# Decoder layer: contexts split by GpSimd in three pieces between VectorE's steps, two contexts transposed by DMA, key-value products of two batches in turn

**Profile.** How to read it: one execution, slowest core, us unless ns; L and a number is a source line. 1 busy time by engine, 2 the same in 40 slices (tenths; PEclk the granted TensorE clock), 3 DMA queues, 4 the chain that set the end, 5 groups by cost and what they waited for, 6 DMA issues and landing times.

```text
span 444.0 us, 7554 instructions
## 1 busy us (share of the span) xinstructions
PE 415.6 (94%) x2812; PEld 246.1 (55%) x2812; DVE 346.5 (78%) x641; ACT 276.9 (62%) x362; POOL 63.9 (14%) x60
## 2 busy tenths in 40 slices
PE   7999999798999998998999999999998999999991
PEld 4698644344455454444555456555685666666651
DVE  4598769999999889899899998979768655444334
ACT  4446749978968749858859788767534222333333
POOL 3251620600060050060050010000211000000000
PEclk9999999899999999999999999999999999999997
DMA  8952326899999999999999999999999999999421
GB/s 252 378 132 71 87 71 116 157 176 207 217 208 186 182 184 191 216 191 196 223 192 189 160 211 191 199 156 190 188 259 226 244 260 247 246 270 251 68 48 43
DMA packets 234765, 83.03 MB, mean 187 GB/s; under 512 B 194472, under 2 KB 234216, under 8 KB 234472
## 3 DMA queue, kind: packets, MB, share of 16 engines
q1 hardware_dynamic: 234490, 82.31, 91.5%
q10 hardware_dynamic: 238, 0.23, 0.1%
HBM read 33.83 MB, written 0.46 MB: 77 GB/s over the span
## 4 chain that ended last, share of the span: by engine, by line
PE 58%; DVE 26%; DMA 8%; ACT 3%; issue 3%; SPq 1%; DVEq 0%; ACTq 0%
DVE ra L1531 11%; PE ps L846 10%; DVE ra L1506 9%; DMA ra<-ra 7%; PE ps L1091 6%; PE ps L1050 5%; PE ps L1019 4%; PE ps L803 4%; PE ps L805 3%; PE ps L804 3%; PE ps L1077 3%; PE ps L858 3%; PE ps L773 2%; PE ps L896 2%; PE ps L736 2%
## 5 line engine op out<-in xcount | busy, mean ns | idle before, releaser
L1531 DVE SCALAR_TENSOR_TENSOR ra<-ra,rr 128x1500 f16<-128x1500 f32 x56 | 104.8, 1871 | 7.3 <-DMA ra<-ra 5.5
L846 PE MATMUL ps<-ra,c 128*128 128x448 f16 x504 | 103.2, 352 | 2.8 <-DVE oT L1539 2.4
L1230 ACT ACTIVATE ra<-ra,nm 128x1500 f32<-128x1500 f32 x56 | 86.5, 1545 | 26.5 <-DVE nm L1506 26.5
L1506 DVE CUSTOM_DVE_ANT_0 ra<-ps,rb 128x1500 f32<-128x1500 f32 x56 | 96.3, 1720 | 6.5 <-PE ps L805 4.7
L1239 ACT ACTIVATE ra<-ra,rr 128x1500 f16<-128x1500 f32 x56 | 86.0, 1535 | 17.0 <-issue 14.1
L846 PEld LDWEIGHTS ps<-ra,c 128*128 128x128 f16 x504 | 48.3, 98 | 47.5 <-issue 4.4
L803 PE MATMUL ps<-rb,rc 128*128 128x500 f16 x168 | 63.4, 378 | 3.3 <-ACT rb L1208 3.3
L805 PE MATMUL ps<-rb,rc 128*128 128x500 f16 x168 | 63.4, 377 | 0.0
L804 PE MATMUL ps<-rb,rc 128*128 128x500 f16 x168 | 63.2, 376 | 0.0
L531 POOL CAST c<-rb 128x1536 f16<-128x1536 f32 x8 | 11.7, 1464 | 137.3 <-DMA rb<-in_ctx 127.3
L803 PEld LDWEIGHTS ps<-rb,rc 128*128 128x128 f16 x168 | 16.4, 98 | 21.3 <-ACT rb L1208 4.8
(11 more groups left out here) (212 smaller groups left out, 569.8 us busy)
## 6 DMA issues: line engine op xcount, KB each, us to landing
ra<-in_L_ffn_w_gate SPq DMA_DIRECT2D x6, 768.0 KB, 5.6
ra<-in_L_ffn_w_up SPq DMA_DIRECT2D x6, 768.0 KB, 7.7
ra<-in_L_ffn_w_down SPq DMA_DIRECT2D x6, 768.0 KB, 10.3
rb<-in_ctx SPq DMA_DIRECT2D x16, 256.0 KB
ra<-in_L_xattn_Wq SPq DMA_DIRECT2D x1, 2048.0 KB, 10.9
ra<-in_L_xattn_Wo SPq DMA_DIRECT2D x1, 2048.0 KB, 17.9
ra<-ra SPq DMA_TRANSPOSE x124, 4.2
rb<-in_ctx SPq DMA_DIRECT2D x8, 192.0 KB
```

What stands on the lines that cost most here:

```text
L846: last = nc.tensor.matmul(o, c16[:, (g // 2) % 4, ch, t, :], PT[:, ph, t, cols], start=(t == 0 and ch == 0 and ph == 0), stop=(t == KT - 1 ...
L1230: nc.scalar.activation(sc[:, n % 3, :], sc[:, n % 3, :], ACT.Exp, bias=nm[:, n % 3:n % 3 + 1], scale=-1.0, accum_out=rs[:, n % 3:n % 3 + 1 ...
L1506: nc.vector.tensor_tensor_reduce(out=sc[:, n % 3, :].rearrange("p (k s) -> p k s", s=KB), in0=ps[:, NB * (n % 2):NB * (n % 2 + 1), 0:KB], ...
L1531: nc.vector.scalar_tensor_tensor(PL[:, m % 2, 0:SK], sc[:, m % 3, :], rr[:, m % 3:m % 3 + 1], PH[:, m % 2, 0:SK], ALU.mult, ALU.subtract). ...
```

**Starting point.**

| what | value |
|---|---|
| time, median of 3 (lowest, highest) | 445.79 us (445.06, 446.2) |
| the profiled execution: time, span | 445.72 us, 444.0 us |
| busy over the span: PE, DVE, ACT, POOL | 94%, 78%, 62%, 14% |
| chain that ended last: PE, DVE, DMA, ACT | 58%, 26%, 8%, 3% |
| first and last mask step (L1506) start at | 57.54 us, 307.56 us |
| stretch 20 to 40 us: busy PE, DVE, ACT | 19.74, 18.35, 11.70 us of 20 |
| stretch 80 to 95 us: busy PE, DVE; granted clock | 11.95, 14.66 us of 15; 0.89 |
| low half of P (L1531), 56 of them: least, median, longest | 1768, 1780, 4534 ns |
| mask step (L1506), 56 of them: least, median, longest | 1704, 1720, 1722 ns |

**Computes.**

```python
# linear attention (8 heads of 32): key-value products, then the queries
vk  = jnp.einsum('bhen,bhdn->bhed', v_pad, k)
out = jnp.einsum('bhed,bhdn->bhen', vk, q)
x = _layernorm(x + attn)
# cross attention (16 heads of 128 on 8 kv heads)
scores = jnp.einsum('bhtd,bhsd->bhts', q, k) / scale      # k = ctx @ Wk
attn = softmax(where(mask, scores, -inf))
out = jnp.einsum('bhts,bhsd->bhtd', attn, v)              # v = ctx @ Wv
x = _layernorm(x + out @ Wo)
```

**Modification.**

1. GpSimd's split of a context is made in three pieces of 4 blocks (128 x 512 each: CAST, then subtraction). In the loop, each piece waits for a low half of P (`p_low`), so that it starts when VectorE goes on to its next mask step; the spreading of the mask waits for such a step too. The split of context 3 moves from batch 0 into batch 1. The load of a part of the next context waits only for its own piece.
2. Contexts 0 and 1 are transposed into `cT` by DMA (two transposes each, of 128 x 1536 float16) ahead of the loop, no more by TensorE. The three transposes of context 0 in the front with their copies, and the three of context 1 in steps 4 to 6 of the loop, are gone. Since the front has three fills fewer, the banks of its last 10 fills are counted on by 3, and a fill looks up which one had its bank before it.
3. The key-value products (G) and the products of the queries with them (lin) take the two batches of a pair in turn for each half of the heads, not one batch after the other.

```diff
 FRONT = [... ("proj", 4, "v"), ("W2", 4, "b"), ("x1T", 2, "b"),
-         ("cT", NB, "av"), ("W2", 4, "b"), ("Qt", 6, "b")]
+         ("W2", 4, "b"), ("Qt", 6, "b")]
+LAST_FILLS = 10
...
+        self.bank = [(f + skipped * (f >= len(self.by) - ahead)) % 8 for f in range(len(self.by))]
+    def earlier(self, f):
+        same = [g for g in range(f) if self.bank[g] == self.bank[f]]
+        return same[-1] if same else None
...
 def context_at_step(n):
     c, j = n // QT + 1, n % QT
-    if c == 1:
-        at = {4: (0, 6), 5: (1, 7), 6: (2, 6)}
-    elif c % 2:
+    if c % 2:
...
-    return (c, *at[j]) if c < B and j in at else None
+    return (c, *at[j]) if 2 <= c < B and j in at else None
...
             def load_context(b, part):
                 if b >= 1:
-                    sp.wait_ge(ctx_split, b)
+                    sp.wait_ge(ctx_split, NB * (b - 1) + part + 1)
...
+            def transpose_whole(b):
+                sp.wait_ge(ctx_split, NB * (b + 1))
+                for hl in range(2):
+                    sp.dma_start_transpose(cT[:, b, hl, :].rearrange("p (k t) -> p k t", t=P),
+                                           c16[:, b, hl].rearrange("p k d -> p (k d)")).then_inc(cT_dma[b], 16)
+
             for part in range(3):
                 load_context(1, part)
+            transpose_whole(0)
             load_mask(1)
             for part in range(3):
                 load_context(2, part)
+            transpose_whole(1)
             load_mask(2)
...
+            def split_blocks(b, u):
+                blocks = slice(TB * u, TB * (u + 1))
+                nc.gpsimd.tensor_copy(c16[:, b % 4, 0, blocks], c_in[:, blocks]).then_inc(ctx_high, 1)
+                pool.wait_ge(ctx_high, NB * b + u + 1)
+                nc.gpsimd.tensor_tensor(c16[:, b % 4, 1, blocks], c_in[:, blocks], c16[:, b % 4, 0, blocks],
+                                        ALU.subtract).then_inc(ctx_split, 1)
+
             def split_context(b):
+                pool.wait_ge(ctx_dma, 64 * (b + 1))
+                for u in range(NB):
+                    split_blocks(b, u)
+
+            def split_in_loop(b):
                 pool.wait_ge(ctx_dma, 64 * (b + 1))
                 if b >= 4:
                     pool.wait_ge(pv_done, 2 * b - 6)
-                nc.gpsimd.tensor_copy(c16[:, b % 4, 0], c_in).then_inc(ctx_high, 1)
-                pool.wait_ge(ctx_high, b + 1)
-                nc.gpsimd.tensor_tensor(c16[:, b % 4, 1], c_in, c16[:, b % 4, 0], ALU.subtract).then_inc(ctx_split, 1)
+                for u in range(NB):
+                    pool.wait_ge(p_low, QT * (b - 2) + u + 1)
+                    split_blocks(b, u)
 
             def spread_mask(b):
                 pool.wait_ge(mask_dma, 16 * (b + 1))
                 if b >= 2:
-                    pool.wait_ge(masked, QT * (b - 1))
+                    pool.wait_ge(p_low, QT * (b - 1) + 4)
...
-            split_context(3)
+            split_in_loop(3)
             for b in range(2, B):
                 spread_mask(b)
                 if b + 2 < B:
-                    split_context(b + 2)
+                    split_in_loop(b + 2)
...
-            for b in range(B):
-                front_wait(pe, "kv", b // 2)
-                o = fill("G", b)
-                r = HALF * (b % 2)
+            for j in range(NT):
+                front_wait(pe, "kv", j)
+                o = [fill("G", 2 * j), fill("G", 2 * j + 1)]
                 for c in range(CC):
-                    last = nc.tensor.matmul(o[:, HC * VW * c:HC * VW * (c + 1)],
-                                            k_sb[r:r + N, b // 2, P * c:P * (c + 1)],
-                                            v_aug[r:r + N, b // 2, HC * c:HC * (c + 1), :], start=True, stop=True)
-                last.then_inc(filled, 1)
+                    for k in range(2):
+                        r = HALF * k
+                        last = nc.tensor.matmul(o[k][:, HC * VW * c:HC * VW * (c + 1)],
+                                                k_sb[r:r + N, j, P * c:P * (c + 1)],
+                                                v_aug[r:r + N, j, HC * c:HC * (c + 1), :], start=True, stop=True)
+                        if c == CC - 1:
+                            last.then_inc(filled, 1)
...
                 for k in range(2):
-                    b = 2 * j + k
-                    front_wait(pe, "G", b)
-                    for c in range(CC):
+                    front_wait(pe, "G", 2 * j + k)
+                for c in range(CC):
+                    for k in range(2):
+                        b = 2 * j + k
                         last = nc.tensor.matmul(o[HALF * k:HALF * (k + 1), HC * VW * c:HC * VW * (c + 1)],
...
-            pe.wait_ge(ctx_split, 1)
-            for u in range(NB):
-                transpose_context(fill("cT", u).bitcast(F16), 0, u).then_inc(filled, 1)
...
             def score(n):
                 b, j = divmod(n, QT)
-                if j == 0 and b >= 1:
-                    pe.wait_ge(cT_copied, NB * b)
+                if j == 0 and b < 2:
+                    pe.wait_ge(cT_dma[b], 32)
+                if j == 0 and b >= 2:
+                    pe.wait_ge(cT_copied, NB * (b - 1))
```

More of the change, by code:

```diff
@@ L81, with __init__ @@
 LATE_HEADS = QH - FIRST_HEADS
+LAST_FILLS = 10
 class Fills:
-    def __init__(self, plan):
+    def __init__(self, plan, ahead, skipped):
         self.where, self.by = {}, []
@@ L328, in decoder_kernel @@
         dT_dma = [sem(f"dT_dma{k}") for k in range(2)]
+        cT_dma = [sem(f"cT_dma{k}") for k in range(2)]
         cT_trans, cT_copied = sem("cT_trans"), sem("cT_copied")
@@ L361, in decoder_kernel @@
         y_added, shift_set, out_act = sem("y_added"), sem("shift_set"), sem("out_act")
-        front = Fills(FRONT)
+        front = Fills(FRONT, LAST_FILLS, NB)
         def front_wait(eng, name, i=0):
@@ L595, in fill @@
                 f = front.at(name, i)
-                if f >= 8:
-                    g = f - 8
+                g = front.earlier(f)
+                if g is not None:
                     if front.takes("v", g):
@@ L601, in fill @@
                         pe.wait_ge(emptied_a, front.emptied("a", g))
-                return ps[:, f % 8, :]
+                return ps[:, front.bank[f], :]
             for i in range(4):
@@ L810, in next_context @@
                 if u == 0:
[L811 to L820, removed]
+                    pe.wait_ge(ctx_split, NB * (c + 1))
+                    pe.wait_ge(oT_low, 2 * (c - 2) + 1 if bank == 6 else 2 * (c - 3) + 2)
+                elif u == 2 and c % 2:
                     pe.wait_ge(pair_sum, c - 2)
                 else:
-                    pe.wait_ge(cT_copied, NB * (c - 1) + u)
+                    pe.wait_ge(cT_copied, NB * (c - 2) + u)
                 transpose_context(ps[:, bank].bitcast(F16), c, u).then_inc(cT_trans, 1)
@@ L833, in weigh @@
                         pe.wait_ge(oT_low, g - 1)
-                    if g % 2 == 0 and g // 2 + 1 < B:
-                        pe.wait_ge(cT_copied, NB * (g // 2 + 1))
+                    if g >= 2 and g % 2 == 0 and g // 2 + 1 < B:
+                        pe.wait_ge(cT_copied, NB * (g // 2))
                     if g % 4 == 3 and g // 2 + 2 < B:
-                        pe.wait_ge(cT_copied, NB * (g // 2 + 1) + 2)
+                        pe.wait_ge(cT_copied, NB * (g // 2) + 2)
                     if g >= 4 and g % 4 < 2:
@@ L861, in project @@
                     last.then_inc(proj_done, 1)
-            for u in range(NB):
-                front_wait(pe, "cT", u)
             for n in range(TILES):
@@ L1209, in copy_cT @@
                                       bank16.rearrange("p (s k) -> p s k", s=2))
-            for u in mine("cT"):
-                copy_cT(0, u, take("cT", u).bitcast(F16)).then_inc(emptied_a, 1)
             for i in LATE_W2:
@@ L1260, in _ @@
                     c, u, bank = context_at_step(n)
-                    act.wait_ge(cT_trans, NB * (c - 1) + u + 1)
+                    act.wait_ge(cT_trans, NB * (c - 2) + u + 1)
                     copy_cT(c, u, ps[:, bank].bitcast(F16)).then_inc(cT_copied, 1)
@@ L1480, in _ @@
                 nc.vector.tensor_tensor(x1T16[:, 1, c, :], o, x1T16[:, 0, c, :], ALU.subtract).then_inc(emptied_v, 1)
-            for u in mine("cT"):
-                nc.vector.tensor_copy(cT[:, 0, :, P * TB * u:P * TB * (u + 1)],
-                                      take("cT", u).bitcast(F16).rearrange("p (s k) -> p s k", s=2)).then_inc(emptied_v, 1)
             for i in LATE_W2:
```

**Outcome.** The kernel now needs 0.7% less time.

The changed kernel took 442.91 us (median of 6, 441.55 to 443.43) against 446.36 us for the kernel before (445.06 to 446.84); the ratio is 0.993, with a 95% interval of 0.9912 to 0.9948. It is faster by 2.3 to 3.9 us. The profiled execution took 442.93 us with a span of 441.2 us, 2.8 us shorter than before.

A forecast was written before the change was run, and what follows sets the result against it. The prediction took TensorE to bound the front and, later in the loop, to be full, with VectorE's stalls on the loop's path. It summed 445.8 - 1.6 (front) - 5.5 (loop) = 438.7 us, range 434.5 to 443.0 us.

The forecast's parts named there:

- The path of the front: Before the first score: context 0's transposes leave TensorE's chain (1.34 us), key-value products run side by side (0.3 us); 1.6 us.
- Low half of P and GpSimd's subtraction exclude each other: Loop, VectorE's path: stalls beside GpSimd's splits leave, 1.6 + 2.8 us, perhaps 3 us at other splits and mask spreadings.
- Context 1's transposes taken from batch 0: Loop, steps 4 to 6: context 1's transposes and copies leave, for about 1.5 us.
- The credit for the loop: Whole loop: of about 9 us found on the path, 5.5 us were counted as gain.
- The discount: Loop: about 9 us cut to 5.5 us, as TensorE is busy 30.00 of 30 us and DMA transposes stand on the chain.
- how it might end slower: Loop: DMA, over 100% share, paces VectorE; stalls return as waits for P's transposes, contexts load later; about 447.5 us, chance 0.04.

**Why the prediction was right in direction and too large.**

The measured gain was 3.5 us (446.36 to 442.91 us), where 7.1 us were forecast: a time of 438.7 us against 442.91 us, barely inside the range of 434.5 to 443.0 us.

**The main cause.** The change took 15.0 us from VectorE's busy time (346.5 to 331.5 us), nearly all of it time that it stood blocked by GpSimd's splits and mask spreadings. In batches 1 to 5, where most of that lay, the loop did not get shorter (158.27 to 158.43 us from mask step 7 to 42), since there P's transposes by DMA, together with the loads of the next contexts, set the pace: VectorE's waits for a transpose in the loop rose from 5.5 to 12.4 us. With the loads of contexts 4 to 7 left out (they are computed with context 3's data), the changed kernel took 437.02 us, 5.9 us less, with 2.9 us of such waits. With 17 us of TensorE's work taken out of that stretch instead (one of the three half products in the weighing), it took 159.44 us, no less than before, and TensorE held 4.2 us of the chain there. TensorE's own bound lies close below: without the loads the stretch took 152.95 us, and TensorE held 101.6 us of the chain. What the change did give came from the front (1.10 us) and from batch 0 (2.68 us), in which the DMA share (the mean busy share of the core's 16 DMA engines, as the profile counts it) is only 0.63 and not 1.1.

**The path of the front: right, a little high.** The prediction had 1.6 us: 1.34 us for the transposes of context 0 and 0.3 us for the key-value products taken in turn. The first mask step came 1.10 us earlier. The products behind the removed transposes began 1.31 us earlier (43.85 in place of 45.16 us) but ended only 1.10 us earlier, as the chain ahead of them had come upon VectorE's work, an eviction of 0.69 us last. The products did run side by side, half of them in 1.16 us where all had taken 3.49 us, but they ended at 25.80 us in place of 25.87 us, as the second half waited for VectorE to empty banks, 0.56 and 0.39 us. The profile before hinted at this: VectorE was busy for 18.35 of 20 us there.

**Low half of P and GpSimd's subtraction exclude each other: right, and the price on VectorE was under-estimated.** The prediction took 1.6 + 2.8 us from two places and 3 us for the rest, together 7.4 us; the profile after shows 15.0 us freed. It read 1.60 us of "issue" on the chain, during a subtraction of GpSimd, as the low half held back. What was held was the product of 128 x 1 numbers ahead of it, which took 2.93 us instead of 0.16 us. Of this product's 18.6 us busy in all, 56 x 0.159 = 8.9 us were its own. The Trainium skill, SBUF — State Buffer, "Who interferes with whom", says that an instruction of VectorE with two inputs in SBUF and one of GpSimd that reads SBUF take a shared pair of ports as an exclusive lock, for the whole instruction. This trace agrees: the low half and the tiny product, both with two inputs in SBUF, stretch (to 4.53 and 3.02 us), while the mask step, with one input in PSUM, stays at 1.72 us throughout. A piece of a split, 0.61 + 1.16 us, that starts with a mask step delays nothing: after the change the longest low half is 1.78 us and the longest tiny product 0.161 us.

**Context 1's transposes taken from batch 0: right in size, but only together with the splits.** 1.5 us were credited. With the whole splits of before, removing these transposes gave batch 0 nothing (33.75 us against 33.74 us). With the splits in pieces it gave 1.96 us (33.02 to 31.06 us), since TensorE otherwise waits 2.96 us for ScalarE's copy of context 1 and then runs at a granted clock of 0.59 in 87 to 91 us. The clock alone is not what batch 0 gained: with the whole splits and without the transposes it was 1.00 there, against 0.95 before, and the batch was no shorter.

**The credit for the loop: the step that failed.** Of about 9 us found in the loop the prediction kept 5.5 us, and from the first to the last mask step the kernel became shorter by 2.15 us (250.02 to 247.87 us). The stalls removed in batches 1 to 5 were credited in part and gave nothing (158.27 to 158.43 us). The discount was made for the wrong resource and was too small. It was argued from TensorE, "busy for 30.00 of 30 us later in the loop"; but with a third of its weighing taken away batches 1 to 5 became no shorter. DMA was mentioned and not priced, though the trace of before had it. P's transposes stood on the chain between the low halves of the tiles of batches 2 and 3:

```profile
150.39 3.83 DMA ra<-ra
...
155.29 5.55 DMA ra<-ra
...
177.97 5.65 DMA ra<-ra
...
188.26 4.57 DMA ra<-ra
```

The DMA share was 1.06 to 1.11 there. SyncE's queue gave 1.8 us on average to each of the 15 or 16 transposes of a batch of 31.5 us, and with the loads it was busy for 149.4 of the 158.27 us of batches 1 to 5, but for only 15.7 of the 33.74 us of batch 0. The prediction's sentence on how it might end slower had the right mechanism, a return of the stalls as waits for P's transposes, but in full; the transfers took the gain of batches 1 to 5 back and no more.

**What stays open.** Whether SyncE's issuing or the DMA engines' work is the harder of the two limits. With the loads issued by GpSimd the kernel took 441.13 us, about 1.7 us less than the change, against 6 us with the loads left out. A transpose held SyncE's queue for 1.74 us on average without the loads and for 1.95 us with the loads in GpSimd's queue, so the queue's time seems to hold waiting for the engines too. Spreading P's transposes over two queues was not tried.

**What to carry to other kernels.**

When VectorE is freed, ask what it waits for next in each stretch, not over the whole loop: it had waits for transposes of only 5.5 us before, but a DMA share above 1 and a transfer queue busy for 149.4 of 158.27 us were the sign that a speed-up there could turn into such waits. Two changes that remove stalls at the same point can give little one by one and more together, so test the pair as well: in batch 0 the splits in pieces gave 0.72 us and taking away context 1's transposes nothing, both together 2.68 us. Small work on GpSimd is placed well under an instruction of VectorE that reads PSUM, in pieces that are done before VectorE's next long instruction with two inputs in SBUF.

**What the runs showed of the hardware.**

- A VectorE instruction on 128 x 1 numbers took 3.02 us instead of 0.159 us beside GpSimd's subtraction over 128 x 1536, which took 3.10 us. In the chain of waits such a stall, 2.93 us long, showed as 1.60 us of "issue" and not under any of the large lines.
- Matmuls of 56 rows in float32 that alternate between the two halves of the array's rows took 1.16 us for 16, where one batch after the other took 3.49 us for 32: about a third less each, as long as they did not wait for VectorE.
- A DMA transpose of 128 x 1536 float16 within SBUF held SyncE's queue for 1.4 to 3.4 us, and landed 4.2 to 4.3 us after its issue (median).
